# A graph layer with attention and routed experts: choices by sorting, norms read from PSUM, rows stored ahead of the residual

## The edit

- The two choices: two instructions of VectorE per chunk (`max`, the eight logits sorted; `max_index`, their places) replace the maxima, comparisons and ranks; the softmax is taken over the sorted logits.
- Places are held as pairs of 16-bit values, so that the large one-hot is compared in 16 bits.
- The tokens are computed ahead of the tiles' experts (`meta`); the two weights of a row come after both.
- The rows are normalised ahead of the exponential, and stored ahead of the residual.
- Both batch norms take their statistics from PSUM and scale from PSUM: channels 0 to 127 on VectorE, 128 to 255 on ScalarE, with no copy ahead. Two chunks of the graph's sum, of five, start after the first half; attention's last product comes after these two.
- Ten products of zeros are added at the head of the attention loop.

```diff
 LOOP = """
-S0 T3 S1 W0 G S2 E W1
+Z4 S0 Z3 T3 S1 Z3 W0 G S2 E W1
...
+                elif what[0] == "Z":
+                    pe.wait_ge(v_ready, NT - 1)
+                    keep_warm(int(what[1:]), 7)
```

```diff
 (SyncE)
+            for t in range(NT):
+                sp.wait_ge(x2n_ready, t + 1)
+                sp.dma_start(x2n_rows[t * R:(t + 1) * R, :], x2n[:, t, :]).then_inc(x2n_stored, 16)
             for t in range(NT):
                 sp.wait_ge(mix_added, t + 1)
                 sp.dma_start(out[t * R:(t + 1) * R, :], acc[:, t, :]).then_inc(acc_stored, 16)
-            for t in range(NT):
-                sp.wait_ge(x2n_ready, t + 1)
-                sp.dma_start(x2n_rows[t * R:(t + 1) * R, :], x2n[:, t, :]).then_inc(x2n_stored, 16)
 (ScalarE)
-            def linear_out(layer):
...
-                        nc.scalar.activation(hT[:, m, a * HALF:(a + 1) * HALF], ps[:, 4 * m + a, 0:HALF],
-                                             ACT.Identity, bias=b).then_inc(lin_ready, 1)
+            def normalised(layer, dst):
+                act.wait_ge(factors_ready, layer + 1)
                 for a in range(2):
+                    nc.scalar.activation(dst[:, 1, a * HALF:(a + 1) * HALF], ps[:, 4 + a, 0:HALF], ACT.Identity,
+                                         bias=bshift[:, 1:2], scale=bscale[:, 1:2]).then_inc(bn_right, 1)
...
-            act.wait_ge(logits_ready, 1)
-            nc.scalar.activation(prob[:, :, :], prob[:, :, :], ACT.Exp).then_inc(exp_ready, 1)
             act.wait_ge(shift_ready, 1)
             for t in range(NT):
                 nc.scalar.activation(x2n[:, t, :], acc[:, t, :], ACT.Identity, bias=shift[:, t:t + 1],
                                      scale=rstd[0:R, t:t + 1]).then_inc(x2n_ready, 1)
+            act.wait_ge(logits_ready, 1)
+            nc.scalar.activation(prob[:, :, :], prob[:, :, :], ACT.Exp).then_inc(exp_ready, 1)
```

```diff
 (VectorE, batch norm)
-                        dve.wait_ge(lin_ready, (layer * 2 + a) * KC + m + 1)
-                        last = nc.vector.bn_stats(bst[:, m, a, :], hT[:, m, a * HALF:min((a + 1) * HALF, N)])
+                        dve.wait_ge(lin_ps, (layer * 2 + a) * KC + m + 1)
+                        last = nc.vector.bn_stats(bst[:, m, a, :], ps[:, 4 * m + a, 0:min(HALF, N - a * HALF)])
...
                 for a in range(2):
-                    for m in range(KC):
-                        last = nc.vector.tensor_scalar(dst[:, m, a * HALF:(a + 1) * HALF], hT[:, m, a * HALF:(a + 1) * HALF],
-                                                       bscale[:, m:m + 1], bshift[:, m:m + 1], ALU.mult, ALU.add)
-                    last.then_inc(bn_ready, 1)
+                    nc.vector.tensor_scalar(dst[:, 0, a * HALF:(a + 1) * HALF], ps[:, a, 0:HALF],
+                                            bscale[:, 0:1], bshift[:, 0:1], ALU.mult, ALU.add).then_inc(bn_left, 1)
 (VectorE, choices: 16 operations from the first maximum to top2 go)
+            for t in range(NT):
+                last = nc.vector.max(sorted_v[:, t, :], logit[:, t, :])
+            then(last)
+            nc.vector.tensor_tensor(prob[:, :, :], sorted_v[:, :, :], sorted_v[:, :, 0:1].to_broadcast([R, NT, NX]),
+                                    ALU.subtract).then_inc(logits_ready, 1)
+            for t in range(NT):
+                last = nc.vector.max_index(order[:, t, :], sorted_v[:, t, :], logit[:, t, :])
+            then(last)
+            then(nc.vector.tensor_tensor(tops[:, :, :, :], <iota 0..7>, <order[:, :, 0:2], by choice>, ALU.is_equal))
             nc.vector.tensor_tensor(sel[:, :, :], top1, top2, ALU.add).then_inc(sel_ready, 1)
 (VectorE, places)
-            nc.vector.tensor_tensor(oh_place[:, :, :], iota[0:R, :].unsqueeze(1).to_broadcast([R, 2 * NT, 128]),
-                                    place_i[:, :].unsqueeze(2).to_broadcast([R, 2 * NT, 128]), ALU.is_equal)
+            nc.vector.tensor_tensor(pairs(oh_place, 128),
+                                    iota16[0:R, :].rearrange("p (k j) -> p k j", j=2).unsqueeze(1).to_broadcast([R, 2 * NT, 64, 2]),
+                                    place_2[:, :, :].unsqueeze(2).to_broadcast([R, 2 * NT, 64, 2]), ALU.is_equal)
...
+            (token_2, token_i, empty, dest_i: moved here, ahead of end_e, past, meta, meta_i)
...
+            dve.wait_ge(exp_ready, 1)
+            then(nc.vector.tensor_reduce(den[:, :], prob[:, :, :], AX.X, ALU.add))
+            then(nc.vector.reciprocal(den[:, :], den[:, :]))
+            then(nc.vector.tensor_tensor(wtop[:, :, :], <prob[:, :, 0:2], by choice>, <den>, ALU.mult))
 (TensorE)
             for t in range(2, 4):
                 mix_attention(t)
-            pe.wait_ge(lin_ready, 4 * KC)
+            pe.wait_ge(bn_left, 3)
+            pe.wait_ge(bn_right, 3)
+            mix_gin(0)
+            mix_gin(1)
             mix_attention(4)
-            pe.wait_ge(bn_ready, 4)
-            for t in range(NT):
+            pe.wait_ge(bn_left, 4)
+            pe.wait_ge(bn_right, 4)
+            for t in range(2, NT):
                 mix_gin(t)
```

More of the change, by code:

```diff
@@ L22 @@
 F16 = mybir.dt.float16
+U32 = mybir.dt.uint32
 I32 = mybir.dt.int32
@@ L263, in graph_layer @@
         prob = sb("prob", [R, NT, NX])
-        red = sb("red", [R, NT])
         logit = sb("logit", [R, NT, NX])
@@ L269, in graph_layer @@
         den = sb("den", [R, NT])
-        rank1 = sb("rank1", [R, NT, NX])
+        sorted_v = sb("sorted_v", [R, NT, NX])
+        order = sb("order", [R, NT, NX], U32)
         tops = sb("tops", [R, 2, NT, NX])
         top1, top2 = tops[:, 0], tops[:, 1]
-        rest = sb("rest", [R, NT, NX])
-        pair = sb("pair", [R, 2, NT, NX])
         wtop = sb("wtop", [R, 2, NT])
@@ L289, in graph_layer @@
         tile_i = sb("tile_i", [R, 2 * NT], I32)
-        place_i = sb("place_i", [R, 2 * NT], I32)
+        place_2 = sb("place_2", [R, 2 * NT, 2], F16)
         oh_place = sb("oh_place", [R, 2 * NT, 128], F16)
@@ L351, in graph_layer @@
         agg_ps, agg_ready = sem("agg_ps"), sem("agg_ready")
-        lin_ps, lin_ready, bvar_ready, bstd_ready, bn_ready = (
-            sem(n) for n in ("lin_ps", "lin_ready", "bvar_ready", "bstd_ready", "bn_ready"))
+        lin_ps, bvar_ready, bstd_ready, factors_ready, bn_left, bn_right = (
+            sem(n) for n in ("lin_ps", "bvar_ready", "bstd_ready", "factors_ready", "bn_left", "bn_right"))
         mix_ps, mix_added = sem("mix_ps"), sem("mix_added")
@@ L674, in _ @@
             act.wait_ge(cols_in, 16)
-            linear_out(0)
             bn_std(0)
-            linear_out(1)
+            normalised(0, uT)
             bn_std(1)
+            normalised(1, gT)
             for t in range(NT):
@@ L964, in aggregate, with batch_norm @@
                                                        ps[:, 4 * m + a, 0:HALF], ALU.mult, ALU.add).then_inc(agg_ready, 1)
-            def batch_norm(layer, dst, gcol, becol):
+            def batch_norm(layer, dst, bcol, gcol, becol):
+                bias = cols_sb[:, bcol:bcol + KC]
                 for a in range(2):
                     for m in range(KC):
-                        dve.wait_ge(lin_ready, (layer * 2 + a) * KC + m + 1)
-                        last = nc.vector.bn_stats(bst[:, m, a, :], hT[:, m, a * HALF:min((a + 1) * HALF, N)])
+                        dve.wait_ge(lin_ps, (layer * 2 + a) * KC + m + 1)
+                        last = nc.vector.bn_stats(bst[:, m, a, :], ps[:, 4 * m + a, 0:min(HALF, N - a * HALF)])
                 then(last)
@@ L974, in batch_norm @@
                 last.then_inc(bvar_ready, 1)
+                dve.wait_ge(bvar_ready, layer + 1)
+                then(nc.vector.tensor_tensor(btmp[:, :], bmv[:, :, 0], bias, ALU.add))
+                from_mean = mark(nc.vector.tensor_tensor(btmp[:, :], bias, btmp[:, :], ALU.subtract))
                 dve.wait_ge(bstd_ready, layer + 1)
@@ L977, in batch_norm @@
                 then(nc.vector.tensor_tensor(bscale[:, :], bscale[:, :], cols_sb[:, gcol:gcol + KC], ALU.mult))
-                then(nc.vector.tensor_tensor(btmp[:, :], bmv[:, :, 0], bscale[:, :], ALU.mult))
-                then(nc.vector.tensor_tensor(bshift[:, :], cols_sb[:, becol:becol + KC], btmp[:, :], ALU.subtract))
+                seen(from_mean)
+                then(nc.vector.tensor_tensor(btmp[:, :], btmp[:, :], bscale[:, :], ALU.mult))
+                nc.vector.tensor_tensor(bshift[:, :], btmp[:, :], cols_sb[:, becol:becol + KC], ALU.add).then_inc(factors_ready, 1)
+                dve.wait_ge(factors_ready, layer + 1)
                 for a in range(2):
-                    for m in range(KC):
-                        last = nc.vector.tensor_scalar(dst[:, m, a * HALF:(a + 1) * HALF], hT[:, m, a * HALF:(a + 1) * HALF],
-                                                       bscale[:, m:m + 1], bshift[:, m:m + 1], ALU.mult, ALU.add)
-                    last.then_inc(bn_ready, 1)
+                    nc.vector.tensor_scalar(dst[:, 0, a * HALF:(a + 1) * HALF], ps[:, a, 0:HALF],
```

(47 more changed lines are left out.)

## The computation

```python
xn = layernorm(x)                                   # x: 625 x 256
agg = segment_sum(edge_weight[:, None] * xn[src], dst, 625)   # 20625 edges
h = batchnorm((agg + (1 + eps) * xn) @ W1 + b1, g1, be1)      # over the 625 rows
h = batchnorm(h @ W2 + b2, g2, be2)
x = x + h + attention(xn)                           # 8 heads, second-order kernel, then Wproj
z = layernorm(x)
probs = softmax(z @ gate_w + gate_b)                # 8 experts
top2_vals, top2_idx = top_k(probs, 2)               # two choices of each row
out = x + sum over its two choices e of  val_e * (gelu(z @ fw1[e] + fb1[e]) @ fw2[e] + fb2[e])
```

## The kernel as it stood

| | before |
|---|---|
| median of 3 runs (lowest to highest) | 205.82 us (204.38 to 207.26) |
| profiled execution | 205.08 us |
| its span in the profile | 203.1 us |
| granted TensorE clock, mean | 0.986 |
| busy: PE, DVE, ACT, POOL | 174.9, 126.9, 99.3, 57.7 us |
| first gather issued | 124.52 us |
| first scatter in flight | 138.50 us |

### Profiler output for the unedited kernel

The page is one execution under the profiler, slowest core; times in us unless marked ns, Lnnn a source line. Parts: engine busy times, 40 slices in busy tenths (PEclk is TensorE's granted clock), DMA queues, the critical chain, the costliest instruction groups (busy, mean ns, idle before and its releaser), DMA issues.

```text
span 203.1 us, 4143 instructions
## 1 busy us (share of the span) xinstructions
PE 174.9 (86%) x1283; PEld 115.4 (57%) x1284; DVE 126.9 (62%) x369; ACT 99.3 (49%) x205; POOL 57.7 (28%) x76
## 2 busy tenths in 40 slices
PE   3899899999999998999697957799999999989420
PEld 2466556565565575777466734466677655646310
DVE  2789999899999796127658696334454444534310
ACT  3245675777877884104131722057665666562200
POOL 2088820020100000000000004505555556555533
PEclk9999999999999999999999999999999999999995
DMA  5929900000220000899601231402223332233320
GB/s 128 300 48 335 307 4 0 3 2 3 100 110 0 3 3 2 293 373 366 211 2 39 91 103 43 109 5 26 45 50 52 52 52 34 42 60 55 54 37 6
DMA packets 14479, 18.00 MB, mean 89 GB/s; under 512 B 2475, under 2 KB 11232, under 8 KB 14336
## 3 DMA queue, kind: packets, MB, share of 16 engines
q1 hardware_dynamic: 11343, 14.22, 21.2%
q0 software_dynamic: 2832, 3.51, 10.5%
q10 hardware_dynamic: 288, 0.07, 0.1%
HBM read 15.24 MB, written 3.12 MB: 90 GB/s over the span
## 4 chain that ended last, share of the span: by engine, by line
PE 44%; DMA 30%; DVE 10%; issue 8%; ACT 4%; POOL 1%; SPq 1%; POOLq 0%; DVEq 0%
DMA out_dram<-A_space,dest_i 24%; PE ps L1253 8%; PE ps L1234 7%; PE ps L1268 6%; PE ps L1367 5%; PE ps L1381 4%; DMA x2n_rows<-y 3%; PE ps L1478 2%; DMA x_sb<-x_dram 2%; DVE ss L857 2%; PE ps L1304 2%; DVE acc L815 2%; DMA gT<-x2n_rows,token_i 2%; PE ps L1290 1%; PE ps L1203 1%
## 5 line engine op out<-in xcount | busy, mean ns | idle before, releaser
L574 ACT ACTIVATE arena<-ps,ones_c 125x626 f32<-125x626 f32 x40 | 29.3, 783 | 10.3 <-PE ps L1253 10.3
L527 POOL DMA_INDIRECT out_dram<-A_space,dest_i x14 | 22.2, 1589 | 31.2 <-DMA out_dram<-A_space,dest_i 23.5
L1493 PE MATMUL ps<-arena,hT_uT 128*128 x112 | 27.1, 385 | 4.5 <-DVE y_rows L1150 4.4
L709 ACT ACTIVATE hT_uT<-ps,cols_sb 128x128 f32<-128x128 f32 x56 | 16.1, 368 | 30.0 <-PE ps L1486 29.9
L1478 PE MATMUL ps<-arena,yT 128*128 x56 | 26.5, 596 | 0.6 <-issue 0.3
L1493 PEld LDWEIGHTS ps<-arena,hT_uT 128*128 128x128 f32 x112 | 20.2, 190 | 8.0 <-issue 5.9
L511 POOL DMA_INDIRECT gT<-x2n_rows,token_i x1 | 1.3, 1297 | 71.4 <-DMA x2n_rows<-y 71.4
L795 DVE TENSOR_TENSOR arena<-arena,w 128x630 f16<-128x630 f16 (+1 forms) x48 | 20.5, 470 | 0.0
L704 ACT ACT_TABLE_LOAD x13 | 16.7, 1283 | 7.1 <-issue 6.4
L1253 PE MATMUL ps<-qkT 32*125 32x313 f32 x160 | 18.7, 472 | 0.9 <-ACT qkT L566 0.7
L1234 PEld LDWEIGHTS ps<-arena 128*128 128x128 f16 x324 | 14.1, 98 | 7.4 <-issue 6.4
(11 more groups left out here) (209 smaller groups left out, 269.2 us busy)
## 6 DMA issues: line engine op xcount, KB each, us to landing
arena<-fw_dram SPq DMA_DIRECT2D x16, 512.0 KB, 8.0
qk_space<-fb_dram SPq DMA_DIRECT2D x1, 1024.0 KB, 4.5
wqkv_sb<-wqkvT_dram SPq DMA_DIRECT2D x2, 384.0 KB, 5.3
out_dram<-acc SPq DMA_DIRECT2D x5, 125.0 KB
x2n_rows<-y SPq DMA_DIRECT2D x5, 125.0 KB
gw_sb<-gw_dram SPq DMA_DIRECT2D x2, 256.0 KB, 4.8
x_sb<-x_dram SPq DMA_DIRECT2D x2, 224.0 KB, 4.0
cst_sb<-cst_dram SPq DMA_DIRECT2D x1, 433.0 KB, 5.2
```

What stands on the lines that cost most here:

```text
L527: nc.gpsimd.indirect_dma_start(out=out[:, :], out_offset=bass.IndirectOffsetOnAxis(ap=dest_i[:, g:g + 1], axis=0), in_=y_all[:, g * C:(g + ...
L574: nc.scalar.activation(P[:, n % SLOTS, :, 0:HALF], ps[0:R, b:b + 2, 0:HALF], ACT.Square, bias=ones_c[0:R, 0:1]).then_inc(squares_ready, 1)
L709: nc.scalar.activation(hT_t[:, m, :], ps[:, 1, m * 128:(m + 1) * 128], ACT.Gelu, bias=b).then_inc(gelu_ready, 1)
L1493: last = nc.tensor.matmul(ps[:, 3, 0:C], hT_t[:, m, :], arena[:, bass.ds(e * EXPERT + (KC * HID + m * C), C)], start=(m == 0), stop=(m == ...
```

## Measured

Run time went up by 0.89%.

| | before | after |
|---|---|---|
| median (lowest to highest) | 205.33 us (204.04 to 208.27), 20 runs | 206.69 us (205.72 to 207.79), 20 runs |
| ratio to before, 95% interval | | 1.0089 (1.0065 to 1.0113) |
| profiled execution, its span | 205.08, 203.1 us | 207.57, 205.5 us |
| granted TensorE clock, mean | 0.986 | 0.957 |
| first gather in flight | 124.52 us | 123.13 us |

The kernel is slower, by 0.9%; 204.0 us was forecast. The ratio leaves out the seven slowest runs of the kernel before (207.26 to 208.27 us), taken as disturbed, so it is not the quotient of the two medians.

The account below looks back on a forecast made before the run. The closing chain of scatters, from 138.5 us to the end, was taken as untouched, so only an earlier first scatter counts: 1.3 + 0.9 - 0.4 gives 1.8 us off 205.82, 204.0 us, between 201.9 and 206.0.

Parts of the forecast that it names:

- the batch norms: End of each layer and first layer's scaling: no ScalarE copy (0.53 us), scaling split over two engines; together 1.3 us saved.
- normalising the rows ahead of the exponential: Rows start right behind the shift at 114.7 us instead of 115.62, not waiting for table load and exponential: 0.9 us saved.
- the residual's stores would run beside the first gather: Residual stores follow the rows for about 6 us and share DMA engines with the first gather: 0.4 us lost.
- this earlier start: Second layer: mixing starts earlier but buys little, as the last attention product now stands between the graph products.
- The tokens keep up: Ahead of first gather: one-hots save about 0.5 us, moved tile experts 0.4; sort takes about 2.3 us for 2.8.
- The zeros at the head: Extra zero products on TensorE: fall into its gaps or cost up to 0.3 us.
- the strongest way to the other side: First gather queues behind all residual stores, some 6 us: time 209.9 us; chance of over 2% slower 0.06.

## Review

### Why the prediction was wrong

The forecast was 204.0 us (201.9 to 206.0) against 205.8: 1.3 us from the batch norms, 0.9 from normalising the rows ahead of the exponential, 0.4 given back because the residual's stores would run beside the first gather. Measured were 206.69 us beside 205.33, slower by 0.9%.

- **Main cause: the residual's stores, put behind the rows, collide with the first gather.** In the kernel before they had left the DMA engines by about 116 us (mean share 0.30 between 115 and 116 us, 0.05 in the next), and nothing was in flight when the gather was issued at 124.52 us. After the change the gather takes 5.17 us for 3.11. With the old order put back it is 3.1 us again and the kernel takes 203.81 us (206.69 with it); with the residual held until the gather had landed it is also 3.1 us, and 204.21 us; the kernel before with nothing but the new order of these stores takes 208.47 us beside 204.98, its gather 5.33 us. This is the step of the forecast that failed: 0.4 us was put in for the residual's stores running beside the first gather, and the gather alone lost 2.06. The order of these stores had nothing to win either. In the kernel before the rows did not wait for the residual: the last row took 5.46 us to its landing, 5.25 after the change.
- **A term that was missing: TensorE's clock.** The forecast put it at nothing, without a reason. In the profiled run after the change TensorE waits 2.2 us for the weights, works 1.4 us, begins at 126.24 to wait for the gather, and falls to 1.2 GHz at about 126.5 us; the first expert's product takes 3.62 us for 1.99, and the way from the gather's landing to the first scatter 12.86 for 10.87. With zero products in those gaps and everything else as in the change, that way is 10.87 us again and the kernel takes 204.83. Either of the two waits was followed by the fall without the other. The wait for the weights is the change's own: the weights are computed behind tokens and tile experts, so their product comes 4.2 us behind the product that gives the slots their tokens and not 2.9; with the residual held, and the gather at 3.1 us, the clock fell behind this wait. The wait for the late gather is the collision's: in the kernel before with nothing but the new order, whose wait for the weights was the old 0.93 us, the clock fell behind a wait of 2.95 us for the gather, and the way to the first scatter took 12.24 us. How much of the clock's loss stays when only the order of the stores is put back was not settled: in the one profiled run of that kernel the clock held, and with the gap ahead of the weights filled as well the kernel took 203.47 us, with the clock down in another place.
- **The batch norms: right.** From the start of the aggregation to the logits 33.70 us became 32.55, 1.15 us less where 1.3 was forecast. The first layer gave 0.64 us of it. In the second the graph's sum started 1.35 us sooner, and 0.85 went back, nearly all to the product of attention (0.86) that now stands in the middle of it; the forecast had said that this earlier start would buy little.
- **Rows ahead of the exponential: right.** The table load went behind the rows, which follow the shift at once: 2.90 us from logits to the last row for 3.76, 0.86 less where 0.9 was forecast.
- **The tokens keep up: right.** From the first sort to the sum of the two choices it is 1.88 us where the comparisons took 2.76 (2.3 was forecast), the large one-hot takes 0.82 us for 1.49, and the tokens are written 1.2 us ahead of the rows.
- **The zeros at the head "fall into gaps or cost up to 0.3 us".** They cost 0.5 us on the chain of the profiled run, where the aggregation starts 0.83 us later. The rest lies ahead of the last three of them and is partly scatter between runs: in five profiled runs with the zeros the aggregation starts at 80.95 to 81.56 us, in two without them and without a fall of the clock at 80.73 and 80.53. But without them the kernel after took 209.84 us, 3.1 more, with TensorE at half its clock near 30 us. The forecast had no term for that. The kernel before was not run with the zeros, so what they gain there is not shown.

So the intended gains came, 2.2 us from the aggregation to the stored rows (0.83 had been lost ahead of it), and 4.05 us were lost behind them: 2.06 to the collision and 1.99 to the clock. The danger was seen, as the strongest way to the other side, but with the whole of the stores ahead of the gather, at 209.9 us (its own terms, 205.82 less 2.2 and some 6 more, give 209.6). What happened lies between the two.

That the collision might cost more than 0.4 us could have been seen in the trace before, though not its size. In the stretch in which only rows were being stored the mean share of the DMA engines was about a third (0.33 to 0.35 between 118 and 122 us). That can be sixteen engines at a third or some five at full load, and the row does not tell which. The Trainium skill, "DMA: Bandwidth & Descriptors", section "Why a DMA increments its semaphore by 16 and not by 1", says that a copy is spread over the largest number of engines, up to sixteen, that divides the slowest dimension of both its sides. By that an estimate for stores of 125 rows is five engines; the share of 0.34 of sixteen, 5.4 engines, is near it. The same page of the Trainium skill, section "Queues, rings and completion order", has each engine take turns between queues packet by packet; by that the gather's rows on the engines of the stores wait their turns while the others finish. The trace agrees as far as it goes, with the share at 0.93 as the gather comes in and 0.52 for its last 1.3 us, but no row here names the engine of a packet, so this way of the collision is not shown; that the stores cause it is.

### What to carry to other kernels

Ask of every transfer that is moved what will be in flight beside it at its new place: here five stores that nothing waited for at that moment cost the gather beside them 2 us, and a low mean share of DMA does not say that there is room. Work that is moved later on one engine can open a gap on another, as the weights did; where TensorE comes out of a wait, read the granted clock of the next stage and not only the length of the wait. An exchange of two loops that costs nothing by its own instructions deserves a run by itself.

### What the hardware showed that was not expected

- With the residual's stores in flight (a mean DMA share of 0.34) the gather of 128 rows, an issue of GpSimd, took 5.14 to 5.39 us in four kernels, and 3.1 us in three without the stores.
- The fall of TensorE's clock is not fixed to one place. The same gap of 2.2 us ahead of the weights' product was followed by a whole clock in one profiled run (old order of the stores) and by half of it in another (residual held); with a gap of 0.93 us there the clock fell behind the late gather; and in one profiled run it fell ahead of all these waits, at the gate's products.
- VectorE's sort is cheap on short rows: five `max` of 125x8 took 0.44 us together, and the five searches for their places 0.8 us, 0.14 us from one search to the next.
- VectorE's statistics cost the same from PSUM as from SBUF (0.49 us each for 313 columns), while its scaling costs more from PSUM (0.56 us for 0.38).
